# One maximum ahead of one exponential a tile, and the attention columns of the graph heads beside the first head's weights

**Profiler page.** How to read it: one execution, slowest core, us unless ns; L and a number is a source line. 1 busy time by engine, 2 the same in 40 slices (tenths; PEclk the granted TensorE clock), 3 DMA queues, 4 the chain that set the end, 5 groups by cost and what they waited for, 6 DMA issues and landing times.

```text
span 3022.6 us, 47320 instructions
## 1 busy us (share of the span) xinstructions
PE 2654.9 (88%) x17446; PEld 1957.3 (65%) x17540; DVE 2060.8 (68%) x5487; ACT 1224.7 (41%) x2273; POOL 824.6 (27%) x641
## 2 busy tenths in 40 slices
PE   5789899898989989899898989989899898989976
PEld 4366757666576766667667576666667666576664
DVE  5685876848577584866858577584866758577463
ACT  1234353443524434353443525334353434435341
POOL 1031422313232231422323132231423323132231
PEclk8799999998999999899998999989999999999987
DMA  4000000000000000000000000000000000000000
GB/s 134 2 13 1 22 1 15 8 8 15 1 15 8 15 8 1 22 1 15 8 15 8 1 15 8 15 8 1 22 1 15 8 15 8 1 8 8 1 8 7
DMA packets 29763, 36.73 MB, mean 12 GB/s; under 512 B 2272, under 2 KB 23648, under 8 KB 29536
## 3 DMA queue, kind: packets, MB, share of 16 engines
q1 hardware_dynamic: 29536, 33.69, 3.6%
HBM read 25.30 MB, written 8.39 MB: 11 GB/s over the span
## 4 chain that ended last, share of the span: by engine, by line
PE 56%; DVE 25%; issue 8%; ACT 6%; POOL 5%; DMA 0%; DVEq 0%; another core or an unknown queue 0%; SPq 0%; POOLq 0%; ACTq 0%
PE bank L619 13%; PE bank L576 8%; PE bank L820 7%; DVE bank L1138 5%; PE bank L703 4%; POOL exp_b L494 4%; PE bank L709 4%; PE bank L686 3%; PE bank L693 3%; PE bank L570 3%; PE bank L591 3%; DVE exp_b L1126 3%; PE bank L829 2%; PE bank L747 2%; DVE o_t L1189 2%
## 5 line engine op out<-in xcount | busy, mean ns | idle before, releaser
L619 PE MATMUL bank<-vals_b,exp_b 128*128 128x257 f32 x2560 | 683.5, 414 | 89.9 <-POOL exp_b L494 79.3
L494 POOL TENSOR_TENSOR exp_b<-exp_b,edge_t 128x512 int32<-128x512 int32 x320 | 454.5, 1435 | 1071.4 <-DVE exp_b L1126 1071.4
L619 PEld LDWEIGHTS bank<-vals_b,exp_b 128*128 128x128 f32 x2560 | 496.9, 204 | 253.8 <-POOL exp_b L494 129.5
L963 ACT ACTIVATE h_sb<-bank,rden_g_b 128x256 f32<-128x256 f32 x320 | 151.6, 474 | 709.6 <-DVE rden_g_b L1304 709.5
L1138 DVE CUSTOM_DVE_ANT_0 bank<-bank,edge_bias 128x512 f32<-128x512 f32 x512 | 338.4, 722 | 23.5 <-PE bank L637 21.8
L1113 DVE CUSTOM_DVE_ANT_0 picked<-bank,edge_bias 128x512 bf16<-128x512 f32 x384 | 241.4, 682 | 104.6 <-PE bank L591 104.4
L1126 DVE TENSOR_TENSOR exp_b<-exp_b,low_b 128x512 f32<-128x512 f32 x320 | 259.0, 832 | 74.9 <-ACT low_b L879 74.5
L911 ACT ACTIVATE exp_a<-bank 128x512 f32<-128x512 f32 x512 | 263.9, 608 | 95.5 <-remote 52.7
L858 ACT ACTIVATE vals_b<-bank 128x512 f32<-128x512 f32 (+1 forms) x192 | 100.8, 536 | 466.0 <-PE bank L820 280.8
L482 POOL TENSOR_TENSOR rstd_a<-var_eps_a,neg_half 128x4 f32<-128x4 f32 x48 | 51.2, 1067 | 763.4 <-DVE var_eps_a L1079 763.4
L820 PE MATMUL bank<-wo_sb,ht_all 128*128 128x259 f32 x1024 | 233.6, 383 | 0.8 <-ACT ht_all L858 0.8
(11 more groups left out here) (185 smaller groups left out, 5255.8 us busy)
## 6 DMA issues: line engine op xcount, KB each, us to landing
x_t<-in_x_t SPq DMA_DIRECT2D x16, 512.0 KB, 3.6
xa<-in_x SPq DMA_DIRECT2D x16, 512.0 KB, 3.7
out<-h_sb SPq DMA_DIRECT2D x16, 512.0 KB, 2.9
exp_b<-in_adj SPq DMA_DIRECT2D x1, 1024.0 KB, 7.3
edge_t<-in_adj_t SPq DMA_DIRECT2D x1, 1024.0 KB, 9.6
wo_sb<-in_L_gnn_W_out SPq DMA_DIRECT2D x1, 1024.0 KB, 8.6
ht_all<-in_L_gnn_W_heads SPq DMA_DIRECT2D x2, 512.0 KB, 7.5
ht_all<-in_L_gnn_a_heads SPq DMA_DIRECT2D x4, 256.0 KB, 7.4
```

The lines of the kernel that those rows point to most:

```text
L494: pool.tensor_tensor(high_exp(idx, j).bitcast(I32), high_exp(idx, j).bitcast(I32), edge_t[:, j, :], ALU.mult)\
L619: last = pe.matmul(bank(key)[:, i * width:(i + 1) * width], high_exp(idx, c)[:, t * P:(t + 1) * P], vals[:, c, 0:width], start=c == 0, sto ...
```

**Old kernel.**

| what | value |
|---|---|
| time, median of 3 | 3022.41 us |
| span of the profiled execution | 3022.6 us |
| PE busy | 2654.9 us (88%) |
| PEld busy | 1957.3 us (65%) |
| DVE busy | 2060.8 us (68%) |
| ACT busy | 1224.7 us (41%) |
| POOL busy | 824.6 us (27%) |
| chain that ended last | PE 56%, DVE 25%, issue 8%, ACT 6%, POOL 5% |

**Task.**

```python
Wh = jnp.einsum('bnf,hfo->bhno', x, W)
f1 = jnp.einsum('bhno,ho->bhn', Wh, a[:, :O])
f2 = jnp.einsum('bhno,ho->bhn', Wh, a[:, O:])
e = f1[:, :, :, None] + f2[:, :, None, :]
e = jnp.where(e > 0, e, LEAKY_ALPHA * e)
e = jnp.where(adj[None, None] > 0, e, NEG_INF)
attn = jax.nn.softmax(e, axis=-1)
return jnp.einsum('bhnm,bhmo->bhno', attn, Wh)
```

**Change tried.** The larger of two exponentials becomes one exponential of the larger argument, taken as `exp(max(below, (1-slope)*g) + top_f + slope*g)`. TensorE spreads three columns (below) ahead of the row maxima, ScalarE copies them to SBUF, VectorE takes the maximum and adds the bank top, and ScalarE takes one exponential in place. There is a fourth attention column, (1-slope)*g. The product fg is gone: its columns stand behind the first head's weights, whose product is 272 columns wide and takes four banks with one tile each; the rounding of f and g now comes at the fourth of them. The feed-forward's hidden layer moves from low_b into ht_all.

```diff
--- before.py
+++ after.py
-TURNS = ("b2 t m3 t b2 m b m b t m b t b m3 b6 m2  ...
+TURNS = ("b2 t m3 t b2 m b2 m b t m b t b m3 b6 m2  ...
...
-        V0, V3 = H0 + 4, F + 4
-        w0_sb = sb("w0_sb", [P, KF, H0 + 3])
+        V0, V3, V1 = H0 + 5, F + 5, F + 1 + 4 * H3
+        w0_sb = sb("w0_sb", [P, KF, H0 + 4])
...
-                             ("wh", wh, KF, H3 * F)):
+                             ("wh", wh, KF, H3 * F + 4 * H3)):
...
-        low_b = sb("low_b", [P, KF, N])
-        fs_t = low_b
+        below_b = sb("below_b", [P, N])
+        fs_t = ht_all[:, KF:2 * KF, :]
...
+        def fills_of(h):
+            return T if h == 0 else 2 if h < H3 else 0
+
+        def columns_of(h):
+            return (h - 1) % H3 * F
...
-            "back": [("x3", k) for k in range(KF)] + ["fg"],
+            "back": [("x3", k) for k in range(KF)],
...
-        fills = {("pre", "g0"): [("g", 0)], ("pre", "fb0"): [("top", 0), ("low", 0)], ("mid", "v"): ["v0", "v1"],
-                 ("back", "fg"): ["fg"]}
+        fills = {("pre", "g0"): [("g", 0)], ("pre", "fb0"): [("below", 0), ("top", 0)], ("mid", "v"): ["v0", "v1"]}
...
-            fills["back", ("g3", h)] = [("g", 1 + h)]
-            fills["back", ("fb", h)] = [("top", 1 + h), ("low", 1 + h)]
+            fills["back", ("g3", h)] = [("g", 1 + h), ("below", 1 + h)]
+            fills["back", ("fb", h)] = [("top", 1 + h)]
...
+            def head_product(b, h, j):
+                key, lo = (f"wh{j}", h), columns_of(h)
+                width, tiles = (F + 4 * H3, (j,)) if h == 0 else (F, (2 * j, 2 * j + 1))
+                for count in highest(b, *free(b, key), *[moved(("x", 3, k)) for k in range(KF)]):
+                    pe.wait_ge(*count)
+                for i, t in enumerate(tiles):
+                    last = product3(bank(key)[:, i * F:i * F + width],
+                                    [lambda k, m=m: m[:, k, t * P:(t + 1) * P] for m in (xu_hi, xu_lo)],
+                                    [lambda k, m=m: m[:, k, lo:lo + width] for m in split["wh"][1:]], KF)
+                last.then_inc(filled(key), 1)
...
-            def spread_f(b, idx):
-                s = stream_and_slope(idx)[0]
-                first = min(idx, 1) if idx <= H3 else idx
-                for key, columns in ((("top", idx), [top_f[:, idx, :]]),
-                                     (("low", idx), [top_f[:, idx, :], *[part[:, idx, :] for part in f_parts]])):
...
-                    spread(bank(key), columns).then_inc(filled(key), 1)
+            def spread_below(b, idx):
+                s, key = stream_and_slope(idx)[0], ("below", idx)
+                for count in highest(b, *free(b, key), sig.value("f_part_" + s, (min(idx, 1) if idx <= H3 else idx, 2))):
+                    pe.wait_ge(*count)
+                spread(bank(key), [part[:, idx, :] for part in f_parts]).then_inc(filled(key), 1)
+
+            def spread_top(b, idx):
+                s, key = stream_and_slope(idx)[0], ("top", idx)
+                for count in highest(b, *free(b, key), sig.value("top_f_" + s, idx)):
+                    pe.wait_ge(*count)
+                spread(bank(key), [top_f[:, idx, :]]).then_inc(filled(key), 1)
...
-                yield "fg"
-                for count in highest(b, *free(b, "fg"), *[moved(("x", 3, k)) for k in range(KF)]):
-                    pe.wait_ge(*count)
-                for t in range(T):
-                    last = product3(bank("fg")[:, t * 3 * H3:(t + 1) * 3 * H3],
-                                    [lambda k, m=m: m[:, k, t * P:(t + 1) * P] for m in (xu_hi, xu_lo)],
-                                    [lambda k, m=m: m[:, k, :] for m in (wa_hi, wa_lo)], KF)
-                last.then_inc(filled("fg"), 1)
                 for h in range(H3 + 1):
-                    if h < H3:
-                        for j in range(2):
-                            yield "wh", h, j
-                            token_product(b, (f"wh{j}", h), j, (xu_hi, xu_lo), "wh", h * F)
+                    for j in range(fills_of(h)):
+                        yield "wh", h, j
+                        head_product(b, h, j)
                     yield "g3", h
                     spread_g(b, 1 + h)
+                    spread_below(b, 1 + h)
                     yield "fb", h
-                    spread_f(b, 1 + h)
+                    spread_top(b, 1 + h)
...
+            def below_out(b, idx):
+                if idx == 0:
+                    needed = [product_of(("sum", G1 - 1), -1), sig.value("with_b2", 1, -1)]
+                else:
+                    needed = [moved(("top", idx - 1)) if idx > 1 else moved(("top", H3 + 1), -1)]
+                drain(b, ("below", idx), below_row(idx), needed=needed)
+
             def exps(b, idx, j):
                 s = stream_and_slope(idx)[0]
-                if j == 0:
...
-                held = (idx - 1) * T + j - SLOTS
-                if idx and held >= 0:
-                    act.wait_ge(*after(b, product_of(("a3", held // T, T - 1))))
-                act.activation(high_exp(idx, j), bank(("top", idx))[:], ACT.Exp, bias=f_and_g(idx)[1][:, j:j + 1]) ...
-                if j >= 2:
-                    act.wait_ge(*after(b, sig.value("larger_" + s, (idx, j - 2))))
-                act.activation(low_exp(idx, j), bank(("low", idx))[:], ACT.Exp, bias=f_and_g(idx)[2][:, j:j + 1]) ...
+                act.wait_ge(*after(b, moved(("top", idx)) if j == T - 1 else sig.value("summed_" + s, (idx, j))))
+                act.activation(high_exp(idx, j), high_exp(idx, j), ACT.Exp, bias=f_and_g(idx)[2][:, j:j + 1])\
+                    .then_inc(sig.raised("exp_" + s, (idx, j)), 1)
...
+                        if h == 0:
+                            drain(b, key, vals_b[:, 0, j, 1:V1], src=bank(key)[:, 0:F + 4 * H3])
...
+                    yield "g3", h
+                    below_out(b, 1 + h)
...
-            def larger(b, idx, j):
-                s = stream_and_slope(idx)[0]
-                dve.wait_ge(*after(b, moved(("low", idx)) if j == T - 1 else sig.value("low_exp_" + s, (idx, j))))
-                dve.tensor_tensor(high_exp(idx, j), high_exp(idx, j), low_exp(idx, j), ALU.max)\
-                   .then_inc(sig.raised("larger_" + s, (idx, j)), 1)
+            def summed(b, idx, j):
+                s = stream_and_slope(idx)[0]
+                if j == 0:
+                    for count in highest(b, product_of(("top", idx)), moved(("below", idx))):
+                        dve.wait_ge(*count)
+                held = (idx - 1) * T + j - SLOTS
+                if idx and held >= 0:
+                    dve.wait_ge(*after(b, product_of(("a3", held // T, T - 1))))
+                dve.scalar_tensor_tensor(high_exp(idx, j), below_row(idx), f_and_g(idx)[3][:, j:j + 1], bank(("top", idx))[:],
+                                         ALU.max, ALU.add)\
+                   .then_inc(emptied(("top", idx)) if j == T - 1 else sig.raised("summed_" + s, (idx, j)), 1)
...
-                yield "fg"
-                dve.wait_ge(*after(b, product_of("fg")))
-                dve.tensor_copy(fg_b[:], bank("fg")[:, 0:T * 3 * H3].rearrange("p (t c) -> p t c", t=T)) ...
-                dve.wait_ge(*after(b, moved("fg")))
-                rounded_g(b, 1, 1 + H3, *[fg_b[:, :, a:a + H3].rearrange("p t h -> p h t") for a in (0, H3)])
+                yield "wh", 0, T - 1
+                for count in highest(b, *[moved((f"wh{t}", 0)) for t in range(T)]):
+                    dve.wait_ge(*count)
+                first = F + 1
+                rounded_g(b, 1, 1 + H3, *[vals_b[:, 0, :, a:a + H3].rearrange("p t h -> p h t") for a in (first, first + H3)])
```

More of the change, by code:

```diff
@@ L211, in gat_mix_program @@
         for h in range(H3 + 1):
-            phases["back"] += ([("wh", h, 0), ("wh", h, 1)] if h < H3 else []) + [("g3", h), ("fb", h)]
+            phases["back"] += [("wh", h, j) for j in range(fills_of(h))] + [("g3", h), ("fb", h)]
             phases["back"] += [("ab", h, j) for j in range(T)]
@@ L414, in _ @@
             for k in range(KF):
-                load("back", given["wh"][:, k, :].rearrange("p (h o) -> p h o", h=H3),
-                     wh[:, k * P:(k + 1) * P, :].rearrange("h p o -> p h o"))
+                for h in range(H3):
+                    load("back", given["wh"][:, k, columns_of(h):columns_of(h) + F], wh[h, k * P:(k + 1) * P, :])
             for h in range(H3):
@@ L664, in pre_stream @@
                 yield "fb0"
-                spread_f(b, 0)
+                spread_below(b, 0)
+                spread_top(b, 0)
             def mid_stream(b):
@@ L807, in att_stream @@
                         yield "a3", h, t
-                        made = [moved((f"wh{i}", h)) if h < H3 else moved(("val", 2 + i)) for i in range(2)]
+                        made = [moved((f"wh{i}", h)) for i in range(fills_of(h))] or [moved(("val", 2 + i)) for i in range(2)]
                         attend(b, 1 + h, ("a3", h, t), (t,), vals_b[:, h % 2], F + 1, () if t else made)
```

(31 more changed lines are left out.)

67 lines of the change are left out of this document (28 added, 39 removed).

**Estimate beforehand.** The prediction took most of the span to hang on TensorE, busy 88% of it. Its terms, 2.4 + 0.1 + 1.5 + 1.5 + 0.5 = 6.0 us a batch, 96 us over 16, gave 3022 - 96 = 2926 us, from 2865 to 2985 us.

**Outcome.** New time over old: 0.9951, so close to no change.

The changed kernel takes 3008.72 us in the median of four runs (3007.33 to 3009.74), beside 3023.93 us for the kernel before on the same chip: a ratio of 0.9951 with a 95% interval of 0.9936 to 0.9965. The profiled execution spans 3005.5 us (3022.6 before).

The account below looks back on a forecast made before the run.

Parts of the forecast that it names:

- The exponentials: At each batch's six graph attentions: fewer spread products 1.5 us, GpSimd's first tile sooner 1.5, cheaper sum 0.5 on the chain.
- four fewer spread products: At each of six graph attentions, 20 spread products take 1.22 us; four fewer save 0.24 us, 1.5 us a batch.
- GpSimd's tiles sooner: First tile reaches GpSimd about 0.7 us sooner; of TensorE's 5 us a batch waiting for GpSimd, 1.5 us come back.
- a cheaper sum: On VectorE, a 746 ns sum replaces the 832 ns larger; 0.5 us a batch of that saving lie on the chain.
- The rounding behind the first norm: At a back stage's start, rounding g and f (1.23 and 1.13 us) hides behind the first norm, saving 2.4 us a batch.
- The merged columns: The 24 products for fg go, 24 others get 16 more columns; 0.1 us a batch for both.
- The slower side: 384 sums at 0.75 us add 61 us of VectorE where it paces row maxima: about 3053 us; chance of slower 0.05.

**Why the prediction was right in direction and wrong in size.**

The forecast was 2926 us (2865 to 2985), 6.0 us a batch less in 16 batches; measured were 3008.7 against 3023.9 us, and 0.3 us a batch more in the steady loop. That the direction came out is luck as far as the argument goes, for the 15 us lie outside the loop that it was about. The main cause is an order, not a duration. The change makes each exponential on ScalarE wait for a sum on VectorE, where before both exponentials came straight from PSUM. The program gives each engine its instructions in a fixed order. ScalarE waited 419 us for sums, and the score exponentials of the second layer's attention that stand behind, and had nothing to wait for, came late: TensorE waited 67.5 us for their banks, where it had waited 0.5 us. Putting VectorE's second sum right behind its first in the last layer's attentions, with nothing else changed, took the kernel from 3009 to 2939 us, and moving one exponential on ScalarE behind four score exponentials took it to 2958 us instead.

**The exponentials, where I took 3.5 us a batch** (four fewer spread products in each of six attentions 1.5, GpSimd's tiles sooner 1.5, a cheaper sum 0.5). The duration was right: the sum took 741 ns against 746 forecast. TensorE's wait for GpSimd in the last layer fell from 79.3 to 27.2 us, 3.3 us a batch, twice what I took. (The forecast called the 79.3 us all of it; another 27.6 us, for the first layer's attention, became 15.0.) From the degree's passes and the last attention through to the next batch's transposes a batch did get 4.5 us shorter. The step that failed is that the first tile reaches GpSimd sooner *everywhere*: I compared the lengths of the two chains and did not ask which queue each new link stands in, and the wait of ScalarE for VectorE's sum has no term in the forecast. The fourth head's first sum stands behind the second layer's reciprocal of 3.36 us, and there GpSimd gets its first tile 5.57 us after the reciprocal's start instead of 4.76 us, 0.8 us later and not 0.7 us sooner. Its second sum stands behind an elu pass that waits for ScalarE in turn. The stretch between the batch's two reciprocals grew from 31.1 to 35.1 us. With the second sum early for that head alone, the reciprocal left where it is, the stretch was 31.8 us and the kernel took 2957 us, so 52 of the 69 us are there. The first sum still stood behind the reciprocal; what that move took away is the second turn. The reciprocal as such was in the way before too: cut to 64 of its 512 columns (part of the second layer left out), it gave 36 us to the kernel before and 51 us to the changed one.

**The rounding behind the first norm, where I took 2.4 us a batch.** The rows said 1.23 and 1.13 us for two casts of 16 columns, and I took them as the casts' own price. They were not: with GpSimd's addition of beta (a row added to the last layer's input, into xbb) moved behind its next one, the kernel *before* did them in 0.21 and 0.24 us and took 2977 us instead of 3024. The changed kernel rounds in 0.2 us as well, but the same addition now runs beside the four passes of the norm, which take 3.27 us there:

```profile
1615.69 3.27 DVE L1103 TENSOR_SCALAR xa<-xa,mv_a,rstd_a 128x256 f32<-128x256 f32 x4
1615.86 2.64 POOL L494 TENSOR_TENSOR xbb<-xb,beta_bc 128x512 f32<-128x512 f32 x2 [1.98 <-DVE h_sb L1361]
1616.25 0.30 PE L575 MATMUL bank<-ident,xa 128*128 128x128 f32 x1 [2.81 <-DVE xa L1103]
1617.43 0.33 PE L575 MATMUL bank<-ident,xa 128*128 128x128 f32 x1 [0.88 <-DVE xa L1103]
1618.70 1.65 PE L575 MATMUL bank<-ident,xa 128*128 128x128 f32 x6 [0.94 <-DVE xa L1103]
```

In the kernel before, the same addition started with the cast:

```profile
1619.81 2.52 POOL L489 TENSOR_TENSOR xbb<-xb,beta_bc 128x512 f32<-128x512 f32 x2 [1.99 <-DVE h_sb L1337]
1619.88 1.23 DVE L1089 CAST g_r<-fg_b 128x16 bf16<-128x16 f32 x1
```

So the wait went from the casts to the norm. Of the 2.4 us, the stretch from the split of the last layer's input (the pass that writes xu_lo) to the split of the first norm's output (xt_lo) gave 1.2 us, 13.7 for 14.9 us. With that addition moved in both kernels, the kernel before takes 2977.5 us and the changed one 2986.6 us: the change as it stands is then 9 us *slower* (intervals of the ratios to the kernel before 0.9838 to 0.9871 and 0.9878 to 0.9905).

The Trainium skill, "SBUF — State Buffer", section "SBUF: two separate sides", has this rule: VectorE and GpSimd share one pair of ports, and whichever of a GpSimd instruction and a VectorE instruction starts first holds it for its whole length, while "the other fully blocks". It holds for VectorE instructions in a two-port mode, and for those with two SBUF inputs where the GpSimd instruction reads SBUF, as this addition does. The trace agrees: the addition's two halves end at about 1617.2 and 1618.5 us (2.64 us from 1615.86), and the transposes of the second and the third tile start at 1617.43 and 1618.70, each just behind one of them, where an undisturbed norm pass is 0.35 us (1.38 us for four). That the norm passes and the casts, each with one SBUF tile to read, run in a two-port mode is not shown by the profile. By the same rule a sum with one operand in PSUM should not contend with GpSimd as the larger of two SBUF tiles does. In keeping with that, GpSimd's masking fell from 1435 to 1289 ns when the sum took the larger's place; no run tests it alone.

**The merged columns, 0.1 us for their products.** This cannot be told apart from the rounding's new place, which comes with it. The two together, forecast at 2.5 us a batch or 40 us, took 9 us from the kernel before by themselves (3022 to 3013 us), and with GpSimd's addition moved in both 2971 against 2977 us, where the intervals overlap. In the changed kernel the merge shortens the stretch up to the first norm's split by 1.2 us a batch and lengthens the one behind it, up to the first product of exp_a with vals_a, from 55.9 to 57.9 us. With the second sums early and that addition moved, the merge is worth 33 us (2937 to 2904 us), as both stretches are then the shorter by it (1.2 and 1.1 us); why the second one turns round, no run shows.

**The clock.** What TensorE loses to a wait can be more than the wait. In the 40 us that start 90 us after xu_lo, about at the first reciprocal of a batch, its granted clock was 1.00, which is 2.4 GHz throughout, in all of nine batches before. After, it was 0.91 in six of nine, so that a part ran at 1.2 GHz, and 1.00 in three (window, its length, busy us of each engine, then the granted clock). The kernel before:

```profile
1700.70:1740.70 40.00, 38.68 (x279) 25.58 (x275) 18.64 (x30) 19.03 (x37) 5.12 (x4) 1.00 0.00 1
```

The changed kernel, two of its batches:

```profile
973.10:1013.10 40.00, 34.80 (x253) 21.52 (x249) 17.81 (x28) 16.88 (x33) 5.10 (x4) 1.00 0.00 1
...
1696.40:1736.40 40.00, 35.88 (x242) 21.08 (x241) 16.71 (x28) 16.54 (x32) 5.12 (x4) 0.91 0.00 1
```

The standstill lies in both kinds. Twelve score products behind it take 0.97 us where the clock is 1.00 and 1.65 us where it is 0.91:

```profile
984.76 0.97 PE L705 MATMUL bank<-qk 32*128 32x512 f32 x12 [3.65 <-ACT exp_a L922]
...
1526.85 1.65 PE L705 MATMUL bank<-qk 32*128 32x512 f32 x12 [3.65 <-ACT exp_a L922]
```

The stretch between the two reciprocals is 34.1 us in the three batches at 1.00 and 35.3 to 35.6 us in the six at 0.91, beside 31.1 us before. So, as an estimate from these batches, about 3.0 of the 4.0 us a batch that it grew are the order itself and 1.0 the clock. Why three batches keep the clock is not shown. With the second sums early the clock in these 40 us is 1.00 in all nine batches again.

**The slower side** that the prediction named, sums at 0.75 us for a larger at 0.59 us, which add 61 us of VectorE ahead of the row maxima (3053 us), did not come. The 0.59 us were the larger undisturbed; its mean was 832 ns, and VectorE's busy time fell by 35 us. The idle time before the row maxima is nearly the same (104.6 and 99.8 us for those of the graph attentions, 23.5 and 22.7 us for those of the second layer). What stays open is the 1.4 us that each kernel with one exponential loses from the first product of exp_a with vals_a to the first reciprocal (20.2 against 18.9 us); no move made here gave it back.

What the kernel did gain, 15 us, is not in the loop. The spans differ by 17 us, 9.9 us ahead of the first batch's last layer and 14.4 us after the last one's began; the loop between costs 7.2 us more. That the ends gain because fewer other streams stand in the queues there is likely and not shown.

**What to carry to other kernels.**

When work moves from one engine to another in a kernel whose engines run fixed interleaved orders, price the queue it joins: list what stands ahead of it there (here a 3.36 us reciprocal, and an elu pass that waits for the other engine) and what stands behind its consumer (here four exponentials that need nothing of it). A chain with fewer microseconds but one more change of engine can lose them all, and issuing one 0.74 us instruction earlier on one engine gave them back with interest here. Where a VectorE pass on a few columns takes over a microsecond, as the casts of 1.23 and 1.13 us did, look at what GpSimd does at that moment before counting on its removal: here it was a wait and not work, and it went on to the pass that ran there next.

**What the runs showed that I had not expected.**

- A cast of 128x16 on VectorE took 1153 ns beside GpSimd's addition and 214 ns without it, and moving that one addition made the untouched kernel 1.5% faster (3024.5 to 2977.5 us), three times the gain of the change under study.
- Cutting one of the two reciprocals of a batch by 448 of its 512 columns took 36 us from the kernel before, though TensorE's waits put down to its product were only 15.5 us. Here the waits put down to an instruction were less than half of what it cost.
- Two moves that help the changed kernel by 51 us (one exponential behind the score exponentials) and by 69 us (second sums early) are not additive: with the early sums and GpSimd's addition of beta moved, the exponential's move made it 23 us slower.
- Behind the same standstill of 3.65 us TensorE went on at a granted clock of 1.00 in some batches of one execution and lower in others, which made about 1 us a batch of difference in the mean.
